# A nine-tap convolution in blocks of sixteen features, its neighbour rows gathered in one operand, and the first token block's second layer begun earlier

**Profile.** The page is one execution under the profiler, slowest core; times in us unless marked ns, Lnnn a source line. Parts: engine busy times, 40 slices in busy tenths (PEclk is TensorE's granted clock), DMA queues, the critical chain, the costliest instruction groups (busy, mean ns, idle before and its releaser), DMA issues.

```text
span 473.3 us, 6751 instructions
## 1 busy us (share of the span) xinstructions
PE 458.7 (97%) x2037; PEld 370.5 (78%) x2037; DVE 393.1 (83%) x598; ACT 284.4 (60%) x529; POOL 340.6 (72%) x276
## 2 busy tenths in 40 slices
PE   5899999999999999999999999999999979999997
PEld 3777788878888888888788888888786658787875
DVE  3699999989999899999988999999986886454431
ACT  5467686757666766666767666675676763433210
POOL 2539999869999978999987899999896882121000
PEclk9999999999999999999999999999999999999999
DMA  8474644250000002000000300000200001111112
GB/s 318 161 233 138 210 134 157 111 194 2 1 1 0 2 1 89 1 1 1 0 2 12 150 1 0 2 0 2 89 2 0 28 1 46 44 46 45 46 46 88
DMA packets 11316, 28.45 MB, mean 60 GB/s; under 512 B 1264, under 2 KB 1776, under 8 KB 10000
## 3 DMA queue, kind: packets, MB, share of 16 engines
q1 hardware_dynamic: 11136, 27.76, 16.9%
q10 hardware_dynamic: 144, 0.26, 0.2%
HBM read 23.82 MB, written 4.19 MB: 59 GB/s over the span
## 4 chain that ended last, share of the span: by engine, by line
PE 85%; POOL 6%; issue 4%; ACT 2%; DVE 2%; DMA 1%; ACTq 0%; POOLq 0%; DVEq 0%
PE psum L428 38%; PE psum L440 19%; PE psum L501 8%; PE psum L452 6%; PE psum L413 3%; PE psum L509 2%; PE psum L489 2%; POOL acc L804 2%; PE psum L401 2%; PE psum L474 1%; POOL resid L822 1%; PE psum L398 1%; PE psum L417 1%; PE psum L465 1%; DVE acc L912 1%
## 5 line engine op out<-in xcount | busy, mean ns | idle before, releaser
L428 PE MATMUL psum<-mixed,wgu 128*128 128x512 f32 x896 | 245.4, 392 | 0.2
L912 DVE SCALAR_TENSOR_TENSOR acc<-psum,kc,acc 128x512 f32<-128x512 f32 x336 | 234.5, 743 | 6.7 <-ACT acc L591 3.5
L428 PEld LDWEIGHTS psum<-mixed,wgu 128*128 128x128 f32 x896 | 167.2, 188 | 37.7 <-ACT part L603 1.2
L822 POOL TENSOR_TENSOR resid<-resid,part 128x512 f32<-128x512 f32 x112 | 146.1, 1304 | 4.2 <-ACT part L603 3.4
L440 PE MATMUL psum<-hid,wd 128*128 128x512 f32 x448 | 137.6, 392 | 0.0
L591 ACT ACTIVATE acc<-psum,kc 128x512 f32<-128x512 f32 x112 | 76.3, 684 | 67.9 <-PE psum L428 55.1
L804 POOL TENSOR_TENSOR acc<-acc 128x512 f32<-128x512 f32 x56 | 74.2, 1325 | 35.1 <-ACT acc L583 33.1
L440 PEld LDWEIGHTS psum<-hid,wd 128*128 128x128 f32 x448 | 84.1, 188 | 18.7 <-issue 0.5
L923 DVE SCALAR_TENSOR_TENSOR resid<-psum,kc,resid 128x512 f32<-128x512 f32 x112 | 82.7, 741 | 3.0 <-PE psum L440 3.0
L603 ACT ACTIVATE part<-psum,kc 128x512 f32<-128x512 f32 x112 | 76.0, 681 | 2.8 <-PE psum L440 2.8
L810 POOL TENSOR_TENSOR hid<-acc,hid 128x512 fp32r<-128x512 f32 x56 | 73.1, 1305 | 1.5 <-ACT hid L596 1.5
(11 more groups left out here) (103 smaller groups left out, 315.9 us busy)
## 6 DMA issues: line engine op xcount, KB each, us to landing
load<-codes SPq DMA_DIRECT2D x22, 256.0 KB, 3.4
resid<-codes SPq DMA_DIRECT2D x20, 256.0 KB, 3.5
load<-x_rows SPq DMA_DIRECT2D x4, 1024.0 KB, 5.9
resid<-x_phase SPq DMA_DIRECT2D x4, 1024.0 KB, 4.9
out<-part SPq DMA_DIRECT2D x16, 256.0 KB, 2.0
load<-lora_a SPq DMA_DIRECT2D x1, 1024.0 KB, 4.8
load<-k_raw SPq DMA_DIRECT2D x4, 256.0 KB, 5.8
load<-lora_b SPq DMA_DIRECT2D x1, 1024.0 KB, 4.7
```

Of the source, the lines that this page charges most:

```text
L428: last = pe.matmul(t, wgu_v[:, it, kind, g, :], mixed_v[:, tb % 2, half, g, :], start=(half == 0), stop=(half == 1))
L822: pool.tensor_tensor(r, r, part[:, n % 3, :].rearrange("p (b o) -> p b o", b=BB), ALU.add).then_inc(added, 1)
L912: dve.scalar_tensor_tensor(a, bank(name, u, g), sgu[:, u % IT, kind, g:g + 1], a, ALU.mult, ALU.add).then_inc(freed["dve"], 1)
```

**Starting point.**

| what | before |
|---|---|
| time, median of 3 runs | 474.82 us (474.58 to 475.77) |
| the profiled execution, its own time | 475.09 us |
| its span | 473.3 us |
| TensorE (PE) busy | 458.7 us, 97% |
| VectorE (DVE) busy | 393.1 us, 83% |
| GpSimd (POOL) busy | 340.6 us, 72% |
| ScalarE (ACT) busy | 284.4 us, 60% |
| chain that ended last | PE 85%, POOL 6%, issue 4% |
| passes of the convolution (L452) | 144 |

**Reference program.**

```python
# layer 0
att = softmax(mlp(cond_128))                      # 64 x 8
y = einsum('boi,bih->boh', einsum('bk,koi->boi', att, weight), x) + (att @ bias_k)[:, :, None]
x = x + (silu(y @ gate) * (y @ up)) @ down        # 4-bit codes, 512 -> 1792 -> 512
# layer 1
out = conv_general_dilated(x, weight, padding=[(4, 4)], feature_group_count=4)   # 9 taps along the
out = out + (cond_128 @ c_weight.T)[:, :, None] + fside_S_0[None, :, None]       # features, 4 groups of 8 channels
base = out @ kernel + bias
delta = out @ A_eff(b).T @ B_eff(b).T + out @ A_shared.T @ B_shared.T            # LoRA, per batch group
x = x + base + delta
```

**Modification.** The layout of the features changes from (4 blocks of 128) to a phase order in which 16 features of 8 channels lie on the partitions, so a convolution step q now handles one channel group of one token block. The taps inside the sixteen features need one weight matrix, applied in three passes (hi and lo); the four features on each side, hi and lo, are copied into one further operand of 128 rows by four ScalarE copies of 32 partitions, and two passes do them. That makes five passes instead of nine. The context is added by one VectorE operation per step instead of four ScalarE operations, and its product moves from the start into the main loop, with a transfer of its own. The first token block's four steps begin at units 44, 46, 48 and 50; the other twelve begin one per unit from unit 53. The LoRA products move to units 45 to 48 (A) and 50 and 53 (B), the kernel's split to units 50 to 54, and the products that write the output begin three steps earlier.

```diff
 CONVW_AT = 2 * IT
-LORA_A_AT, LORA_B_AT = UNITS - 8, UNITS
-KERNEL_AT = (UNITS - 8, UNITS - 7, UNITS + 1, UNITS + 2)
-TURN_AT = UNITS - 5
-SPLIT_AT = TURN_AT + 1
-CONV_AT = TURN_AT + 2
-CTX_AT = TURN_AT + 3
-BACK_AT = TURN_AT + 4
-SHARED_AT = UNITS + 2
-AX_AT = UNITS + 3
-LIN_AT = UNITS + 4
+CTX_MM_AT = 2 * IT + 4
+LORA_A_AT, LORA_B_AT = UNITS - 11, (UNITS - 6, UNITS - 3)
+SHARED_A_AT = UNITS - 8
+KERNEL_AT = (UNITS - 6, UNITS - 4, UNITS - 4, UNITS - 3)
+KERNEL_LO_AT = (UNITS - 6, UNITS - 4, UNITS - 3, UNITS - 2)
+SHARED_AT = (UNITS - 1, UNITS + 2, UNITS + 3, UNITS + 4)
+FIRST_TURN = UNITS - 12
+AX_AT = UNITS
+LIN_AT = UNITS + 1
 STEPS = LIN_AT + TB * H // P + 1
 FIRST = 128 + B + 1
-START = dict(w0=128, emb=B, b0=1, w1=128, b1=1, w2=KX, b2=KX, cw=128, fside=1, sel=128, own=B // 4, one=B)
-CONV_W = 3 * P
+START = dict(w0=128, emb=B, b0=1, w1=128, b1=1, w2=KX, b2=KX, sel=128, own=B // 4, one=B)
+CTX = dict(emb=B, cw=4 * P, fside=4)
+NG = S // 8
+CONV_W = 2 * NG * P
+STRIDE = S + 1
...
+def turn_step(q):
+    return FIRST_TURN + 2 * q if q < NG else UNITS - 7 + q
+def back_step(q):
+    return turn_step(q) + (5 if q < NG else 4)
+def at(v, step, count=NQ):
+    return [q for q in range(count) if step(q) == v]
+def slot(q):
+    return q % 2 if q < NG else (0, 2, 1)[(q - NG) % 3]
...
 def second_layer(v):
     out = []
+    for q in at(v, lambda q: turn_step(q) + 3):
+        out.append((("conv", q), "conv"))
     if 0 <= v - LORA_A_AT < PH:
         out.append((("lora_a", v - LORA_A_AT), "dve2"))
-    if v == LORA_B_AT:
-        out.append((("lora_b", 1), "dve2"))
+    if v == CTX_MM_AT:
+        out.append((("ctx",), "dve2"))
+    if v in LORA_B_AT:
+        out.append((("lora_b", LORA_B_AT.index(v)), "dve2"))
     if 0 <= v - LIN_AT < TB * C:
-        out.append((("lin", *divmod(v - LIN_AT, C)), "dve2"))
+        out.append((("lin", *divmod(v - LIN_AT, C)), "lin"))
     if v >= AX_AT and (v - AX_AT) % C == 0 and (v - AX_AT) // C < TB:
-        out.append((("ax", (v - AX_AT) // C), "dve2"))
-    if 0 <= v - CONV_AT < NQ:
-        out.append((("conv", v - CONV_AT), "act2"))
...
+        ar = wgu[:, 3072:6144].rearrange("p (k h t r) -> p h k t r", h=2, k=PH, t=TB)
+        def conv_in_slot(q):
+            at = (0, 3 * TOK, 20 * TOK)[slot(q)]
+            return wgu[:, at:at + 3 * TOK].rearrange("p (x e) -> p x e", x=3)
+        kr = wgu[:, 6144:10240].rearrange("p (k h c m) -> p h k c m", h=2, k=PH, c=C)
+        br = wd[0:96, 0:4096].rearrange("p (t h c m) -> p h t c m", h=2, t=TB, c=C)
+        turned = (load[:, 4096:4608], load[:, 4608:5120])
+        couts = load[:, 0:512]
+        backs = load[:, 512:1024]
...
             def convolve(q):
                 t = claim("conv", q)
+                g = q % NG
                 if q == 0:
-                    pe.wait_ge(conv_lo, 1)
+                    pe.wait_ge(conv_lo, 4)
                 pe.wait_ge(turn_lo, q + 1)
-                n = 0
-                for j in range(3):
-                    for w, x in ((0, 0), (0, 1), (1, 0)):
-                        last = pe.matmul(t, convw[:, w, j * P:(j + 1) * P], cin[:, q % 2, x, :, j:j + P],
-                                         start=(n == 0), stop=(n == 8))
-                        n += 1
+                for n, (w, x) in enumerate(THREE):
+                    pe.matmul(t, convw[:, w, g * P:(g + 1) * P], main_rows(q, x), start=(n == 0), stop=False)
+                pe.wait_ge(around_hi, q + 1)
+                pe.wait_ge(around_lo, q + 1)
+                for w in range(2):
+                    last = pe.matmul(t, convw[:, w, (NG + g) * P:(NG + g + 1) * P], around(q),
+                                     start=False, stop=(w == 1))
+                last.then_inc(filled, 1)
+            def context():
+                t = claim("ctx")
+                pe.wait_ge(ctx_in, 16)
+                for g in range(NG):
+                    last = pe.matmul(t[:, g * B:(g + 1) * B], ctx_part("cw")[:, g * P:(g + 1) * P], ctx_part("emb"),
...
             def turned_hi(q):
                 act.wait_ge(turn_done, q + 1)
-                if q == 0:
-                    act.wait_ge(pads, 1)
+                act.wait_ge(pads, 2 if q < NG else 3)
                 if q >= 2:
-                    is_filled(act, "conv", q - 2)
-                act.activation(cin[:, q % 2, 0, :, 1:1 + P],
-                               turned.rearrange("p (b m) -> p b m", b=QB), ACT.Copy).then_inc(turn_hi, 1)
+                    is_filled(act, "conv", q - 2 if q < NG + 1 else q - 3)
+                act.activation(main_rows(q, 0), turned[q % 2], ACT.Copy).then_inc(turn_hi, 1)
+                act.activation(places(around(q, slice(0, 32)))[:, :, 0:S - 1], places(turned[q % 2][0:32, :])[:, :, 1:S], ACT.Copy)
+                act.activation(places(around(q, slice(96, 128)))[:, :, 1:S], places(turned[q % 2][96:128, :])[:, :, 0:S - 1],
+                               ACT.Copy).then_inc(around_hi, 1)
+            def around_low(q):
+                act.wait_ge(turn_lo, q + 1)
+                act.activation(places(around(q, slice(32, 64)))[:, :, 0:S - 1], places(main_rows(q, 1)[0:32, :])[:, :, 1:S], ACT.Copy)
+                act.activation(places(around(q, slice(64, 96)))[:, :, 1:S], places(main_rows(q, 1)[96:128, :])[:, :, 0:S - 1],
+                               ACT.Copy).then_inc(around_lo, 1)
...
-                act.activation(lin_in[:, tb % 2, 0, :, (q % 4) * QB:(q % 4 + 1) * QB, :],
-                               backs[q % 2].rearrange("p (b k o) -> p k b o", b=QB, k=PH), ACT.Copy)\
+                g = q % NG
+                act.activation(lin_in[:, tb % 2, 0, :, :, 8 * g:8 * g + 8],
+                               backs.rearrange("p (b k o) -> p k b o", b=BB, k=PH), ACT.Copy)\
                    .then_inc(back_hi, 1)
-            def add_ctx(q):
-                is_filled(act, "conv", q)
-                if q >= 2:
-                    act.wait_ge(back_done, q - 1)
-                for b in range(QB):
-                    n = q * QB + b
-                    last = act.activation(couts[q % 2][:, b * P:(b + 1) * P], bank("conv", q)[:, b * P:(b + 1) * P],
-                                          ACT.Identity, bias=ctxb[:, n:n + 1])
-                last.then_inc(freed["act2"], 1)
...
-                if v == LORA_B_AT:
-                    lora_b_hi(0)
-                if at_step(v, BACK_AT, NQ):
-                    back_in_hi(v - BACK_AT)
-                if at_step(v, SPLIT_AT, NQ):
-                    turned_hi(v - SPLIT_AT)
-                if v in KERNEL_AT:
-                    kernel_hi(KERNEL_AT.index(v))
-                if v == LORA_A_AT + 1:
+                for k in range(PH):
+                    if KERNEL_AT[k] == v:
+                        kernel_hi(k)
+                for q in at(v, lambda q: turn_step(q) + 2):
+                    around_low(q)
+                for q in at(v, back_step):
+                    back_in_hi(q)
+                for q in at(v, lambda q: turn_step(q) + 1):
+                    turned_hi(q)
+                if v == SHARED_A_AT:
...
             def turned_lo(q):
                 pool.wait_ge(turn_hi, q + 1)
-                pool.tensor_tensor(cin[:, q % 2, 1, :, 1:1 + P], turned.rearrange("p (b m) -> p b m", b=QB),
-                                   cin[:, q % 2, 0, :, 1:1 + P], ALU.subtract).then_inc(turn_lo, 1)
+                pool.tensor_tensor(main_rows(q, 1), turned[q % 2], main_rows(q, 0),
+                                   ALU.subtract).then_inc(turn_lo, 1)
...
             def turn(q):
-                tb = q * QB // BB
+                tb, g = divmod(q, NG)
                 dve.wait_ge(added, (tb + 1) * IT * POOLED)
                 is_freed(dve, "down", (tb + 1) * IT - 1, C - 1)
-                dve.wait_ge(turn_lo, q)
-                dve.transpose(turned, resid[:, q * QB:(q + 1) * QB, :, :].rearrange("p b k o -> p (b k o)"))\
-                   .then_inc(turn_done, 1)
+                if q >= 2:
+                    dve.wait_ge(turn_lo, q - 1)
+                    dve.wait_ge(around_hi, q - 1)
+                dve.transpose(turned[q % 2], resid[:, tb * BB:(tb + 1) * BB, :, 8 * g:8 * g + 8]).then_inc(turn_done, 1)
+            def add_ctx(q):
+                tb, g = divmod(q, NG)
+                is_filled(dve, "conv", q)
+                dve.tensor_tensor(places(couts), places(bank("conv", q)),
+                                  ctxb[:, g, tb * BB:(tb + 1) * BB].unsqueeze(2).to_broadcast([P, BB, S]),
+                                  ALU.add).then_inc(freed["conv"], 1)
             def turn_back(q):
                 is_freed(dve, "conv", q)
-                if q >= 2:
-                    dve.wait_ge(back_lo, q - 1)
-                if q < 2:
-                    dve.wait_ge(k_lo, 2 - q)
-                dve.transpose(backs[q % 2], couts[q % 2]).then_inc(back_done, 1)
+                if q:
+                    dve.wait_ge(back_lo, q)
```

(101 more changed lines are left out.)

134 lines of the change are left out of this document (64 added, 70 removed).

**After the run.** The edit hardly moved the run time (+0.22%).

The changed kernel takes 475.53 us (median; 474.16 to 477.21) against 474.59 us before: a ratio of 1.0022 with a 95% interval of 1.0012 to 1.0032. The sixty-four passes are gone, and nothing is gained. The profiled execution of the kernel after took 477.01 us, near the upper end of that range, and has a span of 475.2 us.

The account below looks back on a forecast made before the run. TensorE was taken to set the time nearly everywhere. From 474.8 us: 14.9 off for removed passes, 0.5 added for the context's product, 2.5 off for the hole, 2.6 added for waits, giving 460.5 us, range 456 to 467.

Parts of the forecast that it names:

- the context's product: Context product on TensorE: four small added passes in place of one, well under 1 us, entered as 0.5 us.
- What is removed: Convolution on TensorE: 64 of 144 passes go at 0.233 us each, saving 14.9 us.
- The waits inside the loop: Units 44 to 56: GpSimd, VectorE and ScalarE all nearly full, adding 2 to 3 us of TensorE waits, 2.6 in the sum.
- The hole at the loop's end: 375 to 390 us: the earlier start closes most of TensorE's 3.65 us hole, gaining 2 to 3 us, 2.5 in the sum.
- TensorE would lead alone after the loop: Behind the main loop: TensorE alone sets the time again; no separate size given.
- The way to the other side: Thirteen units: full engines, bound in order, hold TensorE over 1.2 us each; kernel ends near 477 us; slower given 0.04.

**Why the prediction was wrong.**

The forecast was 460.5 us, from 474.8 us, with 456 to 467 us as the range; measured were 475.5 us.

**The main cause.** The 15.4 us that TensorE saves on the convolution come back as time in which TensorE waits. By the spacing of its passes (the start of one to the start of the next, against the usual) it loses 7.2 us more than before between the starts of units 44 and 55, 6.6 us more behind them, slow passes after a hole included, and 2.2 us more in units 31 to 33. Most of the first two come from where small operations stand in the order of VectorE, ScalarE and GpSimd. Three groups of them were moved, with nothing left out: VectorE's context addition and one LoRA split ahead of an eviction, ScalarE's later copies of the shared LoRA operand to later units, GpSimd's clearing of the LoRA operand ahead of leftovers of layer 0. That brought the kernel from 475.5 to 466.2 us, and the two stretches from 82.1 to 78.2 us and from 106.7 to 100.5 us. In the largest hole of the loop, 2.0 us in unit 54, TensorE needed a PSUM bank that held a finished convolution; VectorE had been idle for 2.7 us before, but the operation that empties the bank stood behind an eviction for which VectorE was itself waiting.

Term by term, the forecast is off by 4.6 us in the loop (2.6 us of waits forecast, 7.2 us measured), by 9.1 us behind it (2.5 us to be gained, 6.6 us lost) and by 2.6 us in units 28 to 34 (0.5 us for the context's product forecast, 3.1 us measured); the passes removed gave 0.5 us more than forecast. That makes 15.8 us, against 15.0 us between forecast and measurement.

**What is removed (right).** The forecast took 14.9 us off for 64 passes at 0.233 us. Nine passes took 2.10 us, five take 1.14 us (0.69 and 0.45 us in the chain of waits of the kernel after), so 16 steps save 15.4 us, all of it on the engine that sets the end, as the forecast said.

**The waits inside the loop (wrong by size, and wrong in kind).** The forecast found all the engines "nearly full" between units 44 and 56 and added 2 to 3 us of waits for it. It was 7.2 us, and fullness was not the main reason. Taking 9.4 us of work from ScalarE in that stretch (the narrow copies left out) changed its 82.1 us by nothing; taking 4.7 us from VectorE (the transpose back and a split left out) gained 0.7 us. Moving two VectorE operations ahead of one eviction gained 3.95 us there. A sum of busy times per engine could not have found this: in this kernel a PSUM bank comes round again after eight tiles, and TensorE waits if it has not been emptied by then, so what counts is which operation empties a bank, and what it stands behind.

**The hole at the loop's end (wrong).** The forecast said that the 3.65 us hole between 375 and 390 us would mostly close and that TensorE would lead alone after the loop. In the kernel before, that hole is two waits of 2.3 and 1.1 us before LoRA passes; in the kernel after they are 1.6 and 2.4 us, so nothing closed. A third wait of 3.0 us, further on, is new, and the slow passes behind it cost another 1.8 us; some 2.5 us are lost in unit 55 (smaller losses elsewhere shrank by 0.7 us). GpSimd cleared the LoRA operand only at 389.3 us, behind the residual adds and a convolution split. VectorE reached the last split before the third wait at 411.0 us, after waiting in two steps, 0.5 and 1.6 us, for a copy that ScalarE made last in its step. With these copies at other steps alone the kernel took 473.0 us and the 3.0 us wait was gone. The narrow copies lie on that chain too: without them, in one run, that wait was gone as well, but the kernel still took 475.3 us, because the wait before the first LoRA product grew to 3.3 us and slow passes followed it. With all three groups moved, the two waits at the loop's end were 0.5 and 0.6 us: this part of the forecast came true only then.

**What the forecast left out.** The convolution's weights grew from 384 to 1024 columns, and their low half is taken in four VectorE operations in units 29 to 32. From unit 28 to 34 VectorE is busy 35.78 of 35.78 us, so they push evictions back. The four took 4.10 us, against 0.55 us for the one before; at the shortest's 0.41 us each they would have taken 1.66 us (an estimate), and the rest is time beside GpSimd, as shown at the end. With the context's product, 0.89 us on TensorE, which moved there too, units 28 to 34 take 3.1 us longer. I called the product under 1 us, which was right, and priced nothing else. This was read from the two traces and not tried by itself.

**The way to the other side (right in sum, not in mechanism).** It said that full engines might hold TensorE for 1.2 us in each of thirteen units, to 477 us. The sum nearly came true, by luck. But the waits stand in a few places, unit 54 alone losing more than 2 us while unit 53 loses nothing, and they yield to a change of order.

**The early start.** With the five-pass convolution in the order of the kernel before, all steps from unit 51 on, the kernel took 469.5 us. So the early start, with what moved along with it, cost 6 us as it was written. With the three changes of order the early start took 466.2 us, 3.4 us less than the late one. The late start waits as much behind unit 55 (16.3 us) as the changed kernel and was not run with a better order of its own, so what the early start alone is worth stays open.

That leaves 5.7 us to the forecast. Of these 2.6 us are units 28 to 34, and 3.4 us a wait of 1.9 us in unit 55 with slow passes behind it; two waits of 0.8 us for LoRA B's low half are most of what is left in the loop, where the 2.6 us of the forecast were nearly enough (3.2 us). The wait in unit 55 stands in the changed kernel too, 1.4 us long:

```profile
371.01 0.07 DVE L1086 MEMSET wgu<- 64x16 f32 x1
371.16 0.63 ACT L687 ACTIVATE wgu<-load 128x512 fp32r<-128x512 f32 x1 [4.83 <-issue]
...
372.95 0.69 ACT L644 ACTIVATE acc<-psum,kc 128x512 f32<-128x512 f32 x1
...
373.69 0.73 PE L482 MATMUL psum<-hid,wd 128*128 128x512 f32 x2 [1.40 <-ACT acc L644]
```

ScalarE is idle for 4.83 us and begins its split (L687) 0.1 us after VectorE has cleared the borders of a third input slot (L1086); the eviction that TensorE needs (L644) stands behind that split and two narrow copies. It is the same fault of order on another engine. By the code this split writes into a slot whose borders had been cleared long before, so it need not wait for the third clearing; no run tried to leave the wait out.

**What to carry to other kernels.**

When work is sown into a loop whose TensorE goes round a ring of PSUM banks, ask of each operation that empties a bank what stands ahead of it in its engine's order, and put it ahead of anything that waits for TensorE. An engine with idle time in a stretch may still hold TensorE up: the share of busy time says whether the work fits, and only the order says when the bank comes free. When passes are taken from the engine that sets the end, look for the operations that were hidden behind those passes, and where the earlier start meets the leftovers of the stage before.

**What the runs showed of the hardware.**

An operation of VectorE with two operands in SBUF can take much longer beside GpSimd. The convolution weights' low half in the kernel before (L1101) and after (L1165), minimum, median and maximum in ns:

```profile
L1101 DVE TENSOR_TENSOR convw<-load,convw x1: 546/546/546, 198.4 to 198.4; 128x384 fp32r<-128x384 f32 x1
```

```profile
L1165 DVE TENSOR_TENSOR convw<-load,convw x4: 414/1132/1432, 199.1 to 217.6; 128x256 fp32r<-128x256 f32 x4
```

Two thirds of the columns took up to 1432 ns, against 546 ns for all of them, while GpSimd was busy 32.55 of 35.78 us; the split L1019, which also reads two SBUF operands, took 1.80 us once, beside a GpSimd add, and 0.65 us at its shortest, while the evictions, which read PSUM, kept to about 0.74 us. The Trainium skill, page "SBUF — State Buffer", section "SBUF: two separate sides", states that VectorE and GpSimd share a port pair as an exclusive lock, held for the whole instruction, and names VectorE operations with two SBUF inputs, against a GpSimd operation that reads SBUF, among those that take it. The trace agrees with it: 1432 ns is 414 ns and a wait of 1.0 us, less than one GpSimd operation of 1.3 us. The longest of the four and its neighbours on GpSimd:

```profile
204.54 1.29 POOL L855 TENSOR_TENSOR acc<-acc 128x512 f32<-128x512 f32 x1
204.68 1.43 DVE L1165 TENSOR_TENSOR convw<-load,convw 128x256 fp32r<-128x256 f32 x1
205.79 1.49 POOL L873 TENSOR_TENSOR resid<-resid,part 128x512 f32<-128x512 f32 x1
```

GpSimd's operation had begun first; VectorE's ended 0.28 us after it, and GpSimd's next one took 1.49 us in place of its usual 1.30 us. The shortest of the four began together with a GpSimd operation, at 199.07 us: there VectorE's took 0.41 us and GpSimd's 1.57 us in place of 1.29 us.

A hole can cost more than its length. After 3.03 us without a pass the next twelve passes, 2.73 us at the usual spacing, took 4.55 us at a mean granted clock of 0.62, in part at the lower of the two levels (1.2 GHz). Behind the 2 us hole of unit 54 the clock stayed at 1.00 in the changed kernel and fell to 0.83 over the same ten microseconds with the shared copies moved; the hole was the same in both. The wait of 2.4 us near 391 us is in both kernels too: over the next 4.1 us the clock was 1.00 in the changed kernel and 0.58 with the shared copies moved. What decides between the two, no run here shows.
